# Issuing a mask product twice in attention slots that hold no expert block

## What was changed

In a slot without an expert block, the mask product of the turned scores is issued twice. The second one begins its accumulation anew (`start=True`) and overwrites what the first left in the bank. In slots with a block nothing changes.

```diff
-            def scores_turned(u):
+            def scores_turned(u, fillers):
                 n, j, b = u // NU, u // GB % HJ, u % GB
                 if u >= 1:
                     pe.wait_ge(exp_done, u)
                 if b == 0:
                     pe.wait_ge(qb_in[j % 2], 16 * (RG + 1) * (2 * n + j // 2 + 1))
                     pe.wait_ge(less_done, u // GB + 1)
-                pe.matmul(ps_x[:], id16[:], bc(maskT16[:], RG), start=True, stop=False, skip_group_check=True)
+                for i in range(1 + fillers):
+                    pe.matmul(ps_x[:], id16[:], bc(maskT16[:], RG), start=True, stop=False, skip_group_check=True)
...
                 if unit_in(s, TURN_ST) is not None:
-                    scores_turned(unit_in(s, TURN_ST))
+                    scores_turned(unit_in(s, TURN_ST), 0 if BLOCKS_IN[s] else 1)
```

## The computation

```python
scores = jnp.einsum('bhqd,bhkd->bhqk', Q, K) / np.sqrt(D_HEAD)
causal = jnp.tril(jnp.ones((T, T), dtype=bool))
scores = jnp.where(causal, scores, -jnp.inf)
attn = jax.nn.softmax(scores, axis=-1)
ctx = jnp.einsum('bhqk,bhkd->bhqd', attn, V)
```

## Where the time went without the edit

| | |
|---|---|
| time, median of 3 runs | 790.33 us (787.06 to 791.12) |
| the profiled execution | 792.7 us, span 790.8 us |
| mean granted TensorE clock, share of full speed | 0.918 |
| PE busy | 593.9 us (75%), 4270 matmuls |
| DVE, ACT, POOL busy | 432.3, 309.3, 292.4 us |
| mask product of the turned scores (L1555) | 128 matmuls, 52.5 us busy, mean 410 ns |

### Its profile

How to read it: one execution, slowest core, us unless ns; L and a number is a source line. 1 busy time by engine, 2 the same in 40 slices (tenths; PEclk the granted TensorE clock), 3 DMA queues, 4 the chain that set the end, 5 groups by cost and what they waited for, 6 DMA issues and landing times.

```text
span 790.8 us, 14976 instructions
## 1 busy us (share of the span) xinstructions
PE 593.9 (75%) x4270; PEld 455.1 (58%) x4270; DVE 432.3 (55%) x1318; ACT 309.3 (39%) x768; POOL 292.4 (37%) x334
## 2 busy tenths in 40 slices
PE   1344867779687898899799879979778769797823
PEld 1243766778575687677467657746445436564513
DVE  3270446245237654755954874675795785737140
ACT  1321323554353354455354445525325324353511
POOL 2133683128543233504405503521723623305052
PEclk9999777999896799999899999989979979999967
DMA  6905624465486367657435643722633623433000
GB/s 190 284 26 157 185 91 150 118 185 165 147 253 176 98 188 225 197 151 231 141 100 170 196 121 101 244 87 61 193 96 93 198 72 98 151 95 94 1 13 14
DMA packets 103988, 109.85 MB, mean 139 GB/s; under 512 B 14133, under 2 KB 66149, under 8 KB 103909
## 3 DMA queue, kind: packets, MB, share of 16 engines
q1 hardware_dynamic: 97884, 97.14, 42.1%
q0 software_dynamic: 4096, 8.40, 3.8%
q10 hardware_dynamic: 1928, 3.35, 1.4%
HBM read 76.85 MB, written 31.98 MB: 138 GB/s over the span
## 4 chain that ended last, share of the span: by engine, by line
PE 39%; DVE 24%; POOL 15%; issue 8%; ACT 6%; DMA 3%; SPq 2%; DVEq 1%; ACTq 0%; POOLq 0%
PE ps_h L1467 7%; PE ps_o L1476 6%; POOL hs L838 5%; PE ps_m L1607 4%; DVE xn L1058 3%; POOL raw L852 3%; DVE mx L1260 2%; PE ps_s L1532 2%; PE ps_x L1555 2%; PE ps_c L1571 2%; SPq L464 2%; PE ps_s L1533 2%; PE ps_x L1556 2%; PE ps_x L1557 2%; POOL rs L811 2%
## 5 line engine op out<-in xcount | busy, mean ns | idle before, releaser
L741 ACT ACTIVATE pt<-ps_x 128x512 f32<-128x512 f32 x128 | 76.4, 597 | 195.2 <-PE ps_x L1557 194.6
L712 ACT ACTIVATE hid<-ps_h,cols 128x128 f32<-128x128 f32 x368 | 104.9, 368 | 75.1 <-PE ps_h L1467 73.5
L1260 DVE TENSOR_REDUCE mx<-ps_s 128x4 f32<-128x512 f32 x128 | 87.3, 682 | 80.6 <-PE ps_s L1533 80.4
L1467 PE MATMUL ps_h<-ht,w 128*128 128x128 f32 x736 | 113.6, 303 | 16.9 <-ACT hid L712 8.0
L1476 PE MATMUL ps_o<-w,hid 128*128 x736 | 108.6, 295 | 15.6 <-DVE yrow L1172 14.2
L1467 PEld LDWEIGHTS ps_h<-ht,w 128*128 128x128 f32 x736 | 101.5, 213 | 30.2 <-ACT hid L712 13.2
L1476 PEld LDWEIGHTS ps_o<-w,hid 128*128 128x128 f32 x736 | 100.0, 211 | 17.8 <-issue 17.8
L1172 DVE TENSOR_TENSOR yrow<-ps_o,b_b 128x128 f32<-128x128 f32 x92 | 26.4, 287 | 135.4 <-PE ps_o L1476 132.4
L838 POOL DMA_INDIRECT hs<-hrow,pos x64 | 62.8, 981 | 73.6 <-DVE pos L1157 56.1
L852 POOL DMA_INDIRECT raw<-ys,pos x64 | 61.6, 963 | 61.1 <-DMA ys<-yrow 43.7
L1533 PE MATMUL ps_s<-kb,qs 128*128 128x512 f32 x128 | 79.6, 622 | 0.0
(11 more groups left out here) (236 smaller groups left out, 1126.4 us busy)
## 6 DMA issues: line engine op xcount, KB each, us to landing
w<-in_L_cond_exp_w SPq DMA_DIRECT2D x92, 256.0 KB, 3.0
kb<-k_spread SPq DMA_DIRECT2D x128, 64.0 KB
qs<-q_spread SPq DMA_DIRECT2D x32, 256.0 KB
qb<-q_spread SPq DMA_DIRECT2D x128, 64.0 KB
ks<-k_spread SPq DMA_DIRECT2D x32, 256.0 KB
rows<-hs SPq DMA_DIRECT2D x92, 64.0 KB
ys<-yrow SPq DMA_DIRECT2D x92, 64.0 KB
q_spread<-q_h SPq DMA_DIRECT2D x16, 256.0 KB, 3.7
```

Of the source, the lines that this page charges most:

```text
L712: ins = act.activation(hid[i % 2][:, j, :], ps_h[r % 2][:, j * BLK:(j + 1) * BLK], ACT.Relu, bias=cols[:, bass.ds(expert[i] * FT + (R_B1 + ...
L741: act.activation(flat(pt[u % PT_BUFS]), ps_x[:], ACT.Exp).then_inc(exp_done, 1)
L1260: V.tensor_reduce(mx[q % 2][:, b, :], ps_s[:].rearrange("p (i t) -> p i t", i=RG), AX.X, ALU.max).then_inc(mx_done, 1)
L1467: mm = pe.matmul(ps_h[r % 2][:, j * BLK:(j + 1) * BLK], w1[i % W1_BUFS][:, j * P:(j + 1) * P], ht[i % 2][:], start=True, stop=True)
```

## Timing with the edit

Slower: a run takes 1.3% more time than it did.

The changed kernel took 799.97 us (median of four runs, 799.59 to 803.16) beside 790.73 us of the kernel before in the same comparison: a ratio of 1.0132, with an interval of 1.0089 to 1.0176. So the change costs 7 to 10 us.

What follows compares the result with a forecast made beforehand. From about 345 us on, the bound was taken to pass back and forth between TensorE and the other engines; 790.3 + 11 (extra products) - 3 (clock) = 798 us, range 788 to 804 us.

Steps and rivals of the forecast that it cites:

- what passes through TensorE there is not hidden: From about 345 us on, an extra product on the chain, after the exponential's wait, costs 0.23 us behind another matmul.
- about half the extra products cost nothing: Of 88 units with a second product, forty run theirs while TensorE would have waited for VectorE or GpSimd, costing nothing.
- The first mis-sized term: Extra mask products on the path, nearly all between 345 and 745 us: about 47 at 0.23 us, about 11 us slower.
- The second term: TensorE's clock, 0.57 after idling behind a VectorE norm: shortened gaps between slots give back 3 us.
- The rule behind the clock term: Extra products can't run during VectorE norm waits, as TensorE is held in order; they only shorten some gaps between slots.
- 790.3 + 11 - 3 us: Forecast sum: 790.3 us, plus 11 us for extra products on the path, minus 3 us of clock, giving 798 us.
- The strongest way to the other side: Denser TensorE stream avoids most half-speed stretches, extra products hide more often: about 784 us; faster by over 0.5%, chance 0.13.

## Review

### Why the prediction was right

The main cause of the longer time: each extra mask product takes 0.21 to 0.23 us of TensorE's own time at full clock, in its stream and ahead of the products that ScalarE waits for, and it moves the end in every unit in which TensorE or its turn-taking with ScalarE is the last to finish. (A unit is the attention of one batch and four heads. There are 128, numbered from 0, and the last 64 run after the last expert block. The chain of waits is the work that ended last, followed back from the last instruction.) In the kernel before, the chain runs through the mask product in 33 of the 88 units that got a second one, 25 of them among the last 64 units. 33 x 0.23 us is 7.6 us; two comparisons measured ratios worth 10.4 us (7.0 to 13.9) and 7.4 us (4.9 to 9.9). With 128 columns in place of 512, and as many instructions, the kernel took only 2.1 us more than before (-0.2 to 4.4); with two extra products in place of one, 16.6 us more (14.3 to 19.0).

- The prediction said that what passes through TensorE there is not hidden, at 0.23 us a product. This held: in units 122 to 126, where the engines only take turns, the time from one exponential to the next rose from 1.54 to 1.76 us, and to 1.97 us with two extra products. The Trainium skill, page "TensorE: Matmul & The Clock Gate", section "Wait — 56ns, not 53.3ns?", gives 215.7 ns from start to start for back-to-back matmuls of 512 columns at full clock. The trace agrees, with 0.21 to 0.22 us for each.
- It said that about half the extra products cost nothing, since they run where TensorE would have waited. This held: 55 of the 88 are in units whose mask product is off the chain of the kernel before, and 45 are off the chain of the changed kernel. With only the 24 products before the last 64 units the ratio was 1.0017 (0.9994 to 1.0040), and only 8 of those units lie on the chain before.
- The first mis-sized term is the number on the path, put at 47. It came from the mask product's 15.2 us of the chain between 345 and 745 us, divided by a mean of 0.27 us to 56 products, of which about five in six were taken to have a second one. Counted one by one there are 51 pieces in that stretch (mean 0.30 us: 10 are of 0.39 us, behind a wait, and 8 of 0.45 us, at half clock). The larger error is the share: 33 of the 51, about two in three, belong to units with a second product, so it is 7.6 us and not 11. The count on the chain before is a lower bound, as long as nothing else grows shorter, since the extra products move the chain: that of the changed kernel runs through 43 doubled mask products, whose second ones hold 10.6 us of it.
- The second term is the clock, from which the prediction took back 3 us. Its size stays open; it was probably smaller. In the last 64 units the 34 second products on the chain of the changed kernel hold 8.2 us, which bounds their cost; 6.0 us were measured. So the clock and everything else together gave back at most about 2.2 us there, and by the same count at most 3.8 us in all (10.6 us on the chain, 6.8 us measured from unit 16 to unit 127). Two extra products brought no higher clock than one (0.96 in both) and cost another 6.6 us over the last 64 units, for the 6.0 us of the first, so the higher clock can hardly have paid for much more than the difference, which is within the 1 us to which these stretches are good. This is argued, not shown.
- The rule behind the clock term held in part. TensorE is held in order during VectorE's norm, the extra products cannot run there, and after the last of these waits the clock fell as before (0.68 over the next 3.8 us, for 0.57). But the prediction let the products shorten only some gaps between slots. They also shortened the waits for the norm, as TensorE came to them later: two waits went from 2.4 to 1.6 us, and where the clock had fallen behind them to 0.55 and 0.78 in the kernel before, it stayed at 1.00 in the changed one.
- That 790.3 + 11 - 3 us came within 2 us of the 799.97 us is in part luck. The number on the path was 14 above the count on the chain before, about 3 us, as much as was taken back for the clock; with 33 products and the same 3 us the sum would have been 795 us, without the 3 us 798 us.
- The strongest way to the other side, a denser stream that avoids the half-speed stretches, did in part occur: over the last 64 units the granted clock rose from 0.93 to 0.96. It was worth less than the extra work, as the bound of 2.2 us on all that came back in that stretch shows.

### What to carry to other kernels

Extra work on an engine that is 75% busy is not hidden in the other 25%: count, piece by piece along the chain of waits, in how many places the instruction stands there, and multiply by its streamed length. Do this for the instances that change, not for the line as a whole, and do not divide a share by a mean length, for the pieces at a wait or at half clock are longer than a streamed one. The result is a lower bound, as the chain moves to the work that grew: here 33 places became 43. Moving such work ahead of a wait, into a bank that is free, does not make it free: over the last 64 units the extra products cost 4.0 us there, for 6.0 to 7.2 us behind the wait, at much the same granted clock (0.96, for 0.95 to 0.96).

### What the runs showed of the hardware that was not expected

The granted clock over the last 64 units was higher with the extra products (0.96 for 0.93), though they cannot run in the long waits, after some of which the clock falls. As a share of 1.00 that is about 28 us at half speed before (2 x 0.07 x 202 us) and 17 us after (2 x 0.04 x 208 us). With two extra products it was 0.96 as well, so a second extra product brought no more. The rows of TensorE from unit 64 to 127 (us, busy and matmuls, granted clock, DMA share, GB/s) in the kernel before:

```profile
544.80:747.00 202.20, 160.83 (x1218) 0.93 0.38 109
```

with one extra product:

```profile
546.30:754.50 208.20, 172.32 (x1282) 0.96 0.37 106
```

and with two:

```profile
545.00:759.90 214.90, 184.66 (x1346) 0.96 0.35 103
```

Where the clock stayed up can be read from TensorE's waits for VectorE's norm. The extra products stand ahead of these waits in TensorE's order, so TensorE comes to them later and idles for a shorter time; by as much as the wait is shorter, their time is hidden. The last 64 units have four such waits. The first product after the first two of them, with the idle time in brackets, in the kernel before:

```profile
571.84 0.76 PE L1508 MATMUL ps_m<-cst,xn 128*128 128x128 f32 x4 [2.40 <-DVE xn L1058]
...
627.68 0.66 PE L1508 MATMUL ps_m<-cst,xn 128*128 128x128 f32 x4 [2.38 <-DVE xn L1058]
```

and in the changed kernel:

```profile
573.35 0.66 PE L1508 MATMUL ps_m<-cst,xn 128*128 128x128 f32 x4 [1.61 <-DVE xn L1058]
...
631.05 0.66 PE L1508 MATMUL ps_m<-cst,xn 128*128 128x128 f32 x4 [1.58 <-DVE xn L1058]
```

Before, the granted clock was 0.55 over the 3.8 us from the first of these products on, and 0.78 over the 3.8 us from 631.58 us on, a little behind the second; in the changed kernel it was 1.00 in both places. The same two waits were 1.5 to 1.7 us long, and followed by 1.00, in the second trace of the change and in the two kernels with extra products for the last 64 units alone; with only the 24 earlier products they were 2.5 us, followed by 0.60 and 0.62.
